# Spreading a sequence's stages over one more step of a software pipeline

## The diff under test

Stage C is split: R (routing weight, its root and the transposes) of sequence k-2 runs in step k, C (the expert products) of k-3 and D of k-4. So there is one step more at the end; the transposed first-layer output `x1T` has four buffers instead of two and `rootT` two instead of one. The root transposes move to the end of a step, behind the logits, and ScalarE copies `rootT` near the start of the next step. ScalarE's `exp_neg` moves from the start of step k+1 to the end of step k; VectorE's residual add moves from the end of a step into the next one. Eight steps are written out before the loop, which makes two turns. In the first steps, VectorE instead of GpSimd scales the values of sequence 0, the splitting of the expert weights moves from step 1 to step 2, step 1 puts the attention product behind the first values and scores, and the 20 filler matmuls (`keep_warm`) are gone.

```diff
@@ buffers and steps
-        x1T = [sb(f"x1T{i}", [P, 2, T], F16) for i in range(2)]
+        x1T = [sb(f"x1T{i}", [P, 2, T], F16) for i in range(4)]
-        rootT = sb("rootT", [P, T])
+        rootT = [sb(f"rootT{i}", [P, T]) for i in range(2)]
...
-            for k in range(4):
-                step(k, k % 4, k // 2, "ABCD"[:k + 1])
-            with eng.Fori(1, SEQ // 4) as turn:
+            for k in range(8):
+                step(k, k % 4, k // 2, "ABRCD"[:k + 1])
+            with eng.Fori(2, SEQ // 4) as turn:
                 for n in range(4):
-                    step(turn * 4 + n, n, turn * 2 + n // 2, "ABCD")
-            for n, k in enumerate(range(SEQ, SEQ + 3)):
-                step(k, k % 4, k // 2, "ABCD"[n + 1:])
+                    step(turn * 4 + n, n, turn * 2 + n // 2, "ABRCD")
+            for n, k in enumerate(range(SEQ, SEQ + 4)):
+                step(k, k % 4, k // 2, "ABRCD"[n + 1:])
@@ GpSimd
-                m, c, d, par = k - 1, k - 2, k - 3, turn4 % 2
+                m, r, c, d, par = k - 1, k - 2, k - 3, k - 4, turn4 % 2
-                if C:
-                    routing_weight(c)
-                    root_of_weight(c)
+                if R:
+                    rank_differences(r)
+                if B:
+                    after(pool, y_stats, 1, m, 1)
+                    after(pool, x1_set, 1, m, 0)
+                    token_scale(m, 0, y_scale, 2)
+                if R:
+                    routing_weight(r)
+                    root_of_weight(r)
...
-                if A:
+                if A and not is_step(k, 0):
                     after(pool, inv_set, 1, k, 1)
...
-                if B:
-                    rank_differences(m)
-                if A:
-                    after(pool, y_stats, 1, k, 1)
-                    after(pool, x1_set, 1, k, 0)
-                    token_scale(k, 0, y_scale, 2)
@@ ScalarE
                 if A:
-                    if is_step(k, 1):
-                        high_parts()
                     after(act, w_made, 1, k, 1)
                     act.activation(wT[:], bank_a[:], ACT.Identity, bias=c_sb[:, 0:1]).then_inc(w_kept, 1)
+                    if is_step(k, 2):
+                        high_parts()
+                if C:
+                    after(act, rootT_made, 1, c, 1)
+                    after(act, g_set, NB - SH, c, SH - NB)
+                    act.copy(rootT[1 - par][:], bank_b[:]).then_inc(rootT_kept, 1)
...
                     after(act, x1T_made, 1, m, 1)
-                    after(act, h_made, NB, c, 0)
-                    act.copy(x1T[1 - par][:].rearrange("p a t -> p (a t)"), bank_o[:].bitcast(F16)).then_inc(x1T_kept, 1)
+                    after(act, h_made, NB, m, -3 * NB)
+                    act.copy(x1T[(turn4 - 1) % 4][:].rearrange("p a t -> p (a t)"), bank_o[:].bitcast(F16)).then_inc(x1T_kept, 1)
+                    after(act, logits_made, 1, m, 1)
+                    after(act, route, ROUTE, m, 1 - ROUTE)
+                    act.activation(exp_neg[:], bank_b[:, 0:NT * NX].rearrange("p (t e) -> p t e", e=NX), ACT.Exp,
+                                   scale=neg_gate_unit[:, 0:1]).then_inc(exp_neg_set, 1)
@@ VectorE
+                if R:
+                    route_link(r, 6)
+                if is_step(k, 1):
+                    values(k, 0, bank_a)
+                    key_max(k, 0)
+                    key_shift(k, 0)
+                if B:
+                    attended()
                     token_sums(m, y_sb, 0, y_set, y_bn)
...
                     if is_step(k, 0):
+                        dve.wait_ge(inv_set, 1)
+                        dve.wait_ge(v_kept, 2)
+                        dve.tensor_tensor(vn[:], v_sb[:, :, 0:E], prob_inv[:].unsqueeze(2).to_broadcast([P, NT, E]),
+                                          ALU.mult).then_inc(v_scaled, 1)
                         split_gate()
-                    if is_step(k, 1):
+                    if is_step(k, 2):
                         split_experts()
@@ TensorE
-                if C:
-                    after(pe, root_spread, 1, c, 1)
-                    if A:
-                        after(pe, v_kept, 2, k, 2)
-                    for t in range(NT):
-                        last = pe.transpose(bank_b[:, t * P:(t + 1) * P],
-                                            root_wide[:, t * NX:(t + 1) * NX].rearrange("p e c -> p (e c)"), ident[:])
-                    last.then_inc(rootT_made, 1)
                     down_block(c, 0)
                 if B:
-                    if is_step(k, 1):
-                        keep_warm()
...
                 if C:
                     down_block(c, 2)
+                if R:
+                    after(pe, root_spread, 1, r, 1)
+                    if B:
+                        after(pe, exp_neg_set, 1, m, 1)
+                    after(pe, rootT_kept, 1, c, 1)
+                    for t in range(NT):
+                        last = pe.transpose(bank_b[:, t * P:(t + 1) * P],
+                                            root_wide[:, t * NX:(t + 1) * NX].rearrange("p e c -> p (e c)"), ident[:])
+                    last.then_inc(rootT_made, 1)
```

More of the change, by code:

```diff
@@ L241, in step @@
                 if stores:
-                    store(k - 3, 1 - par)
+                    store(k - 4, par)
                 if loads:
@@ L246, in _ @@
             for k in range(4):
-                step(k, k % 2, stores=k >= 3)
+                step(k, k % 2, stores=False)
             with sp.Fori(2, SEQ // 2 - 1) as turn:
@@ L250, in _ @@
                 step(turn * 2 + 1, 1)
-            for k in range(SEQ - 2, SEQ + 3):
+            for k in range(SEQ - 2, SEQ + 4):
                 step(k, k % 2, loads=False)
@@ L313, in step @@
             def step(k, turn4, half_k, stages):
-                A, B, C, D = (x in stages for x in "ABCD")
-                m, c, d, par = k - 1, k - 2, k - 3, turn4 % 2
-                if C:
-                    routing_weight(c)
-                    root_of_weight(c)
+                A, B, R, C, D = (x in stages for x in "ABRCD")
+                m, r, c, d, par = k - 1, k - 2, k - 3, k - 4, turn4 % 2
[8 more added lines that the diff above has]
+                    root_of_weight(r)
                 if B:
@@ L405, in step @@
                     exponentials(k, 0)
-                if C:
-                    after(act, weight_set, 1, c, 1)
+                if R:
+                    after(act, weight_set, 1, r, 1)
                     act.activation(log_weight[:], weight[:], ACT.Ln, bias=weight_floor[:, 0:1]).then_inc(log_set, 1)
-                    after(act, log_set, 1, c, 1)
-                    after(act, root_set, 4, c, 0)
+                    after(act, log_set, 1, r, 1)
+                    after(act, root_set, 4, r, 0)
                     act.activation(root_guess[:], log_weight[:], ACT.Exp, scale=-0.5).then_inc(guess_set, 1)
@@ L416, in step @@
                     square(c, 1)
-                    after(act, root_set, 4, c, 4)
-                    after(act, rootT_made, 1, c, 0)
+                if R:
+                    after(act, root_set, 4, r, 4)
+                    after(act, rootT_made, 1, r, 0)
                     act.copy(root_wide[:], root[:].rearrange("p t e -> p (t e)").unsqueeze(2)
@@ L426, in step @@
                     act.copy(x1_parts[:, HI], x1[(turn4 - 1) % 4][:]).then_inc(x1_hi, 1)
[L427 to L430, removed]
                 if A:
@@ L538, in route_end, with gated @@
                 dve.reciprocal(weight_inv[:], weight_den[:]).then_inc(inverted, 1)
-            def gated(c, b):
+            def gated(c, par, b):
                 after(dve, h_made, NB, c, b + 1)
@@ L544, in gated @@
                 after(dve, rootT_kept, 1, c, 1)
-                dve.scalar_tensor_tensor(out=g_sb[b % 2][:], in0=bank_h[b % 2][:], scalar=0.0, in1=rootT[:],
+                dve.scalar_tensor_tensor(out=g_sb[b % 2][:], in0=bank_h[b % 2][:], scalar=0.0, in1=rootT[par][:],
                                          op0=ALU.max, op1=ALU.mult).then_inc(g_set, 1)
@@ L578, in normalise @@
             def normalise(seq, src, n, dst, scale_set, done):
-                after(dve, z_sum, 1, seq, -2)
+                after(dve, z_sum, 1, seq, -3)
                 after(dve, scale_set, 2, seq, 2)
@@ L587, in step, with attended @@
             def step(k, turn4, half_k, stages):
[L588 to L592, removed]
+                A, B, R, C, D = (x in stages for x in "ABRCD")
+                m, r, c, d, par = k - 1, k - 2, k - 3, k - 4, turn4 % 2
+                def attended():
+                    after(dve, o_made, 1, m, 1)
+                    after(dve, x_in[1 - par], 16, half_k - 1 + par, 16)
+                    after(dve, x1_set, 1, m, 0)
+                    dve.tensor_tensor(y_sb[:].rearrange("p t e -> p (t e)"), bank_o[:],
+                                      x_sb[1 - par][:].rearrange("p t e -> p (t e)"), ALU.add).then_inc(y_set, 1)
+                if R:
```

(74 more changed lines are left out.)

1 line of the change is left out of this document (removed).

## The program it belongs to

```python
q, k, v = X @ Wq.T + bq, X @ Wk.T + bk, X @ Wv.T + bv
s = q @ k.T / sqrt(128);  s[j > i] = -inf
x1 = layernorm(X + softmax(s, axis=-2) @ v)
scores = sigmoid(x1 @ gate_weight.T)
# cw: weights of the best 2 experts of the better of two groups of 4,
#     divided by their sum, times 2.5
routed = einsum('tei,ehi,te->th', relu(einsum('th,eih->tei', x1, up)) ** 2, down, cw)
shared = relu(x1 @ shared_up.T) ** 2 @ shared_down.T
out = layernorm(x1 + routed + shared)
```

## The kernel as it stood

| | before |
|---|---|
| median of 3 runs | 324.38 us |
| profiled execution | 322.13 us |
| its span | 320.4 us |
| TensorE busy | 289.9 us (90%), 2140 matmuls |
| VectorE busy | 237.3 us (74%) |
| ScalarE busy | 175.3 us (55%) |
| GpSimd busy | 106.9 us (33%) |
| chain that ended last | PE 69%, issue 11%, DVE 7%, ACT 5%, POOL 5% |
| mean granted clock of TensorE | 0.976 |

### One profiled run, no edit

The page is one execution under the profiler, slowest core; times in us unless marked ns, Lnnn a source line. Parts: engine busy times, 40 slices in busy tenths (PEclk is TensorE's granted clock), DMA queues, the critical chain, the costliest instruction groups (busy, mean ns, idle before and its releaser), DMA issues.

```text
span 320.4 us, 7541 instructions
## 1 busy us (share of the span) xinstructions
PE 289.9 (90%) x2140; PEld 228.3 (71%) x2140; DVE 237.3 (74%) x925; ACT 175.3 (55%) x390; POOL 106.9 (33%) x209
## 2 busy tenths in 40 slices
PE   4857989999999999997999999997999999998690
PEld 2545668778778777876878787875878787886580
DVE  0528677888898888848887888848788888896553
ACT  2224483746566565736556665634666565756430
POOL 2014342334243343414252343404234342443211
PEclk9989999999999999999999999997999999999976
DMA  4412111021030303030120303030030301010101
GB/s 107 156 33 68 34 34 35 1 65 36 19 83 2 101 0 100 2 100 0 34 65 0 99 0 98 1 100 0 0 99 0 99 0 33 1 35 0 34 14 54
DMA packets 20670, 13.96 MB, mean 44 GB/s; under 512 B 1440, under 2 KB 18336, under 8 KB 20640
## 3 DMA queue, kind: packets, MB, share of 16 engines
q1 hardware_dynamic: 20640, 13.64, 15.0%
HBM read 9.45 MB, written 4.19 MB: 43 GB/s over the span
## 4 chain that ended last, share of the span: by engine, by line
PE 69%; issue 11%; DVE 7%; ACT 5%; POOL 5%; DMA 1%; POOLq 1%; SPq 0%; DVEq 0%; ACTq 0%
PE bank_y L701 20%; PE bank_h L693 16%; PE bank_o L737 11%; PE bank_s L716 9%; PE bank_a L728 4%; DVE g_sb L545 3%; ACT rootT L430 2%; PE bank_b L777 2%; PE bank_a L708 2%; PE bank_b L708 2%; PE bank_b L804 1%; DVE stats L568 1%; ACT probsT L366 1%; POOL x_parts L323 1%; POOL rstd L311 1%
## 5 line engine op out<-in xcount | busy, mean ns | idle before, releaser
L701 PE MATMUL bank_y<-down_sb,r 128*128 128x128 f32 x768 | 105.9, 282 | 0.0
L701 PEld LDWEIGHTS bank_y<-down_sb,r 128*128 128x128 f32 x768 | 96.6, 195 | 12.4 <-issue 7.5
L693 PE MATMUL bank_h<-x1T,up_parts 128*128 128x512 f16 x288 | 78.9, 383 | 1.9 <-DVE g_sb L545 0.5
L378 ACT ACTIVATE r<-g_sb 128x512 f32<-128x512 f32 x96 | 60.0, 626 | 27.1 <-PE bank_y L701 24.4
L545 DVE SCALAR_TENSOR_TENSOR g_sb<-bank_h,rootT 128x512 f32<-128x512 f32 x64 | 43.4, 680 | 19.4 <-ACT rootT L430 14.6
L716 PE MATMUL bank_s<-xT,wT 128*128 128x512 f32 (+3 forms) x128 | 48.0, 459 | 5.4 <-ACT probsT L366 5.4
L737 PEld LDWEIGHTS bank_o<-vn,probsT 128*128 128x128 f32 x320 | 39.0, 196 | 11.0 <-issue 6.7
L366 ACT ACTIVATE probsT<-bank_s,shift 128x512 f32<-128x512 f32 (+1 forms) x64 | 33.5, 528 | 19.9 <-DVE shift L562 19.9
L737 PE MATMUL bank_o<-vn,probsT 128*128 128x128 f32 x320 | 39.4, 280 | 3.5 <-POOL vn L330 3.5
L693 PEld LDWEIGHTS bank_h<-x1T,up_parts 128*128 128x128 f16 x288 | 27.2, 99 | 17.6 <-DVE g_sb L545 4.3
L372 ACT ACTIVATE g_sb<-bank_h 128x512 f32<-128x512 f32 x32 | 19.1, 597 | 28.0 <-PE bank_h L693 27.8
(11 more groups left out here) (97 smaller groups left out, 377.7 us busy)
## 6 DMA issues: line engine op xcount, KB each, us to landing
xT<-XT SPq DMA_DIRECT2D x16, 256.0 KB, 2.9
x_sb<-X SPq DMA_DIRECT2D x16, 256.0 KB, 3.0
out<-z_out SPq DMA_DIRECT2D x16, 256.0 KB, 2.3
up_sb<-up SPq DMA_DIRECT2D x1, 384.0 KB, 4.4
down_sb<-down SPq DMA_DIRECT2D x1, 384.0 KB, 4.9
wq_sb<-Wq SPq DMA_DIRECT2D x1, 64.0 KB, 1.9
wk_sb<-Wk SPq DMA_DIRECT2D x1, 64.0 KB, 2.0
wvr<-WvT SPq DMA_DIRECT2D x1, 64.0 KB, 2.5
```

The source lines that it names most:

```text
L378: act.activation(r2[b % 3][:], g_sb[b % 2][:], ACT.Square).then_inc(r2_set, 1)
L693: last = pe.matmul(bank_h[b % 2][:], up_parts[:, w, b], x1T[par][:, x], start=(n == 0), stop=(n == 2))
L701: last = pe.matmul(bank_y[:, t * E:(t + 1) * E], r2[b % 3][:, t * P:(t + 1) * P], down_sb[:, b], start=(b == 0 and t == 0), stop=(b == NB ...
```

## Timing with the edit

Slower: a run takes 1.4% more time than it did.

The kernel became slower: 327.26 us median of five runs (324.37 to 327.45) against 323.48 (321.08 to 324.69), a ratio of 1.014 with a 95% interval of 1.010 to 1.018 (the two medians alone give 1.012). Timed again beside later experiments, the ratio was 1.011 (1.007 to 1.016).

What follows compares the result with a forecast made beforehand. The prediction took TensorE to bound the middle of the kernel, with gains only where it idles: 4.5 + 1.8 - 0.5 = 5.8 us off 324.4, so 318.6 us, range 314.5 to 323.5.

Steps and rivals of the forecast that it cites:

- first steps, and the longer drain that pays for them: First steps and drain: step 2 becomes a 13 us chain, its work returns in the drain; together 0.5 us lost.
- waits before the root transposes in the last steps: Last steps: TensorE's waits of 1.32 and 2.48 us get filled and the clock should not sag; about 4.5 us off.
- middle (one edge of the loop less): Loop: two turns instead of three, so one edge goes; 1.8 us off.
- The full steps keep their pace: Middle of the kernel: TensorE is busy 19.87 of 20 us, so full steps stay at about 17.8 us.
- the rival: Step ends: transposes wait for ScalarE's logits read, 0.8 us in some 14 steps, 11 us more, about 330 us; slower: 0.12.
- The new first steps: Step 1: 3.52 us idle and 1.28 us fillers go, but it starts hardly earlier, with a better clock; 1 us off.

## Looking back

### Why the prediction was wrong

The main cause of the slower time: the change puts a whole step of expert products, 11.1 us of it in the trace, behind the last attention product, and the first steps, which lose these products, do not become shorter by them. In the profiled executions the way from the last attention product to the end (the drain) grew from 39.3 to 46.9 us, while the start of step 4 came only 0.4 us earlier. Over all traces taken, the drain is 38.1 to 39.3 us in six with the old stages (routing weight and expert products of a sequence in one step), and 46.9 to 48.6 us in six with the spread ones.

By the terms of the prediction, in the two profiled executions:

| | forecast | measured |
|---|---|---|
| first steps, and the longer drain that pays for them | +0.5 us | -0.4 + 11.1 = +10.7 us |
| waits before the root transposes in the last steps | -4.5 us | -3.5 us |
| middle (one edge of the loop less) | -1.8 us | -5.0 us |
| sum | -5.8 us | +2.2 us |

**The step that failed: "the first steps and the longer drain together cost 0.5 us".** I had step 2 at some 13 us without its up and down products, so that the work deferred at the start would pay for the work added at the end. The longer drain got no figure of its own; with 1 us won in step 1 and step 2 going from 16.4 to 13 us, the 0.5 us leaves less than 5 us for it. Step 2 took 17.97 us, and the extra step of the drain 11.1 us. Two things were missed.

- The chain of a step is longer than I took it to be. With filler matmuls (matmuls whose result nobody reads) that keep TensorE's clock at its upper level, step 2 takes 15.54 us without the expert products (in the changed kernel) and 16.36 us with them (old stages, same first steps, fillers in step 1). In both the transposes of the normalised output (`x_parts`) start at almost the same moment, 42.64 and 42.53 us, and their inputs pass from VectorE (the sum behind the attention product, the statistics) to GpSimd (the scale), back to VectorE, then to ScalarE and GpSimd at times that agree within 0.15 us in the two traces. These engines set the length of that step, and the products of TensorE fit into its waits. Taking them out gains 0.8 us there and 0.7 us in step 3, and the drain pays 11.1 us for them.
- With its products gone, TensorE falls to its low clock. In the changed kernel it stood for 1.98, 2.41 and 1.19 us between 23 and 30.3 us of the span and for 2.24, 2.33 and 1.19 us between 38 and 46.7 us, and the granted clock was 0.57 from 26 to 34 us and 0.53 from 40 to 51 us, that is 1.2 GHz for much of the time. Its matmuls on the chain took up to twice their time (2.05 for 1.02 us). With 76 fillers each in steps 1 and 2 the clock stayed at 1.00 in both stretches, and the ratio to the kernel before fell from 1.014 (1.011 when timed again) to 0.998. So the clock costs 1.4 to 1.6%, 4 to 5 us. The Trainium skill, "TensorE: Matmul & The Clock Gate", section "What's actually happening", calls the throttled state the default and activity what releases it; the traces here agree, with 0.53 without the fillers and 1.00 with them. I had counted with a better clock in step 1 and thought of no fall in step 2, and no rival of mine named the clock.

The first of the two could have been read in the trace before. There, in step 2, the same transposes already wait for `x_parts`, with four up blocks and a down block ahead of them:

```profile
45.41 0.62 PE L789 MATMUL bank_o<-ident_half,x_parts 128*128 128x128 f16 x8 [0.21 <-POOL x_parts L323]
```

That is 12.44 us behind the start of the step (32.97 us). With the products gone and the upper clock it is 12.42 us (30.22 to 42.64), so the products ahead of that point were not what made the step long.

With these aids on both sides (no loop, new first steps, fillers), and timed on the same chip, the spread stages stand at 0.993 of the kernel before, even with extra banks for the last sums, and the old stages at 0.977. So about 1.5%, 5 us, are lost to the stages with the clock of the first steps held up on both sides.

**The waits before the root transposes, 4.5 us off: right for the last part, with a loss ahead of it that I left out.** From the first up products of the last sequence to the end it is 20.0 instead of 24.6 us, 4.6 us less: the wait of 2.48 us there is gone, and with it the slow products behind it. But the step of the last attention product, whose wait of 1.32 us is gone as well, became 1.1 us longer (14.65 to 15.76 us), since TensorE now waits there for VectorE to read the last sum (1.12 us) and for `x_parts` (1.49 us). Together 3.5 us are won, and the drain is 11.1 - 3.5 = 7.6 us longer. Giving the sums of two late sequences their own banks, so that the wait for reading the sum vanished, brought nothing: the wait for `x_parts` grew from 1.49 to 2.83 us, as the normalisation chain behind it had not moved.

**One edge of the loop less, 1.8 us off: right. But the middle of the kernel won 5.0 us, and 2 us of that were luck.** Eight written-out steps alone, with nothing else changed, gave a ratio of 0.993 (0.990 to 0.997); in the trace the edge at step 8, which was 2.24 us long, is gone. More written-out code did no harm. The edge that is left became shorter too, which the prediction does not have: 2.0 us at step 12 instead of 4.0, and 1.9 to 2.0 us in all five traces of spread stages with a loop, against 2.8 to 4.0 us in three traces with the old stages. In the trace before, TensorE waits there 2.08 us for the exponentials and the products behind that wait run slowly (2.02 for 1.11 us); in the changed kernel it waits 0.96 us and they do not. Without these 2 us the kernel would have been slower still.

**The full steps keep their pace: right.** They went from 17.35 to 17.28 us; the 17.8 us that I named is an average with the edges in it. The fear behind the rival, that the transposes at the end of a step wait for ScalarE to read the logits, did not come true: the profile shows that wait once, for 0.5 us, in step 2.

**The new first steps.** They bring step 2 forward by 2.4 us, where I had 1 us. With the old stages and eight written-out steps they gave a ratio of 0.987, against 0.993 without them. Part of the gain goes into the low clock, with the 20 old fillers gone: step 2 ran at 0.57 of the clock from 26 to 34 us there and took 17.73 us instead of 16.36. With fillers in the waits of step 1 it is 16.36 again.

What stays open: of the 4 to 5 us that the fillers gave back, the first steps show 3.9 us in the traces (step 4 starts at 62.43 instead of 66.28 us; at 68.30 in the second trace of the changed kernel). The drain of a trace differs by up to 1.7 us with the clock behind its waits, and fillers in the drain of the spread stages were not tried. Nor was a drain in which the last sequences go through the old stages, which might keep the 0.07 us per step and lose nothing.

### What to carry to other kernels

A software pipeline with one stage more pays for the deferred work at the end; it gets it back at the start only if the first steps are bound by that work, and in a step bound by a chain on other engines that work had cost almost nothing (0.8 us of 16.36 here). Before moving work out of a step, follow the chain through the other engines in the trace: if the engine that does the work still waits for it, the step will not become shorter by that work. Fill TensorE's waits in the fill and the drain: the old stages with no loop, the reordered first steps and fillers at both ends took 0.968 (0.964 to 0.972) of the time of the kernel before.

### What was not expected of the hardware

Filler matmuls in the waits cost nothing visible: with 76 in one step, step 2 took 15.54 instead of 17.97 us, at a clock of 1.00 instead of 0.53 to 0.57. An edge of the loop costs TensorE 1.9 to 4.0 us, and VectorE stops there for something that the profile does not name ("issue"). VectorE in the timeline of the changed kernel, in step 12, the first behind the edge:

```profile
210.15 0.19 DVE L515 TENSOR_TENSOR masked<-biased,group_mask 128x32 f32<-128x32 f32 x1 [2.18 <-issue]
```

The Trainium skill, "Runtime: NRT & Kernel Launch", section "Instruction fetch mechanics", says that a taken branch to instructions outside the pages at hand breaks the sequential prefetch, and that the engine then has to wait for the fetch. These traces agree in that VectorE's stop before this instruction appears only behind the edges (3.15 and 3.54 us before the change, 2.18 us after) and is gone when all steps are written out (17.37 to 17.38 us for each step of the old stages from step 4 on); that the stop is the fetch itself no run here shows.
